# Quad groups of four, a first part without additions between its gathers, and a last layer taken block by block

## What was changed

Quads are reduced in groups of four instead of two (16 groups of the whole part become 8), and a piece of the tower stands behind each group from the second on. In the first part GpSimd issues gathers without `halve` and `fold` between them; the transposes wait for the gathers themselves, VectorE sums the gathered rows in one instruction, and the loads of the kernel matrices are paced by ScalarE's copies of the transposes. In the tail, the two blocks of turned sums are transposed and copied one by one, ScalarE's copies of the other blocks of z are put between its last sums, layer 1 of the last part takes each block as it comes, and layer 2 begins with the first three chunks of h1.

```diff
--- before.py
+++ after.py
@@ -56,7 +56,7 @@
 NE = len(EVEN)
-GROUP = 2
+GROUP = 4
 NG = NE // GROUP
@@ -122,11 +122,11 @@
     for _n, _e in enumerate((("h1", 0), ("h1", 1), ("h1", 2), ("h1", 3), ("h2", 0), ("h2", 1), ("y", 0))):
-        BEHIND[_q, 2 * GROUP * (_n + 1) + GROUP - 1] = [(_e[0], _q - 1, _e[1])]
+        BEHIND[_q, GROUP * (_n + 1) + GROUP - 1] = [(_e[0], _q - 1, _e[1])]
     for _a in range(0, STAGES, 2):
...
 ORDER = [e for q in range(NQ) for s in range(NE) for e in AHEAD.get((q, s), []) + BEHIND.get((q, s), [])]
-ORDER += [("xsum", NQ - 1, 0), ("t", NQ - 1, 0)]
+ORDER += [("xsum", NQ - 1, 0)] + [("t", NQ - 1, _b) for _b in range(ZB)]
 PLACE = {e: n for n, e in enumerate(ORDER)}
@@ -210,6 +210,7 @@
         LAST = NQ - 1
+        FIRST_K = STAGES * GATHERS
@@ -232,20 +233,25 @@
             def halve(k):
...
                 pool.wait_ge(gather_landed[k % IN_FLIGHT], (k // IN_FLIGHT + 1) * 16)
-                if k >= GATHERS:
-                    pool.wait_ge(x_folded, (k - GATHERS) // 2 + 1)
+                if k < FIRST_K:
+                    return
+                if k >= FIRST_K + GATHERS:
+                    pool.wait_ge(x_folded, (k - GATHERS - FIRST_K) // 2 + 1)
                 nc.gpsimd.tensor_tensor(x_half[:, t, f, :], at[:, 0:D // 2], at[:, D // 2:D], ALU.add).then_inc(x_halved, 1)
...
                 G, t = divmod(j, TILES)
-                pool.wait_ge(x_halved, 2 * j + 2)
-                if t == 0 and G >= GR:
+                if 2 * j < FIRST_K:
+                    return
+                pool.wait_ge(x_halved, 2 * j + 2 - FIRST_K)
+                if t == 0:
                     pool.wait_ge(x_summed, G - GR + 1)
@@ -260,7 +266,10 @@
                     pool.wait_ge(tr_filled, place_of_stage(q - 1, a))
-                    pool.wait_ge(x_halved, (G - GR + 1) * GATHERS)
+                    if q == 1:
+                        pool.wait_ge(x_summed, G - GR + 1)
+                    else:
+                        pool.wait_ge(x_halved, (G - GR + 1) * GATHERS - FIRST_K)
                     if a // COLS in LAST_TURNED[q - 1]:
@@ -284,7 +293,7 @@
-                    sp.wait_ge(x_halved, 5 * (n - 2))
+                    sp.wait_ge(tr_kept, 3 * (n - 2) // 2)
                 sp.dma_start(k_sb[:, at:at + size, :], kmat[:, at * P:(at + size) * P].rearrange("p (d n) -> p d n", n=P)).then_inc(k_loaded[n], 16)
@@ -333,6 +342,10 @@
                 nc.scalar.activation(z_sb[:, q % 2, ZTURNED:ZTURNED + ZB, :], tr[:, 0:ZB, :], ACT.Copy).then_inc(tr_kept, 1)
+            def keep_block_of_turned(q, b):
+                act.wait_ge(tr_filled, place("t", q, b))
+                nc.scalar.activation(z_sb[:, q % 2, ZTURNED + b, :], tr[:, b, :], ACT.Copy).then_inc(tr_kept, 1)
@@ -381,11 +394,14 @@
                     sums_due(q * NS + s)
-            for step in range(NQ * NS, NQ * NS + max(SUM_BEHIND)):
+            sums_due(NQ * NS)
+            keep_sums_of_x(LAST)
+            keep_z(LAST, NB - 1)
+            sums_due(NQ * NS + 1)
+            keep_block_of_turned(LAST, 0)
+            for step in range(NQ * NS + 2, NQ * NS + max(SUM_BEHIND)):
                 sums_due(step)
-            keep_z(LAST, NB - 1)
-            keep_sums_of_x(LAST)
-            keep_turned(LAST)
+            keep_block_of_turned(LAST, 1)
@@ -409,7 +425,14 @@
                 G = q * STAGES + a
-                dve.wait_ge(x_folded, (G + n) * TILES)
+                if q == 0:
+                    for landed in gather_landed:
+                        dve.wait_ge(landed, (G + n) * GATHERS // IN_FLIGHT * 16)
+                    nc.vector.tensor_reduce(z_nat[:, 0, :, 2 * a:2 * a + 2],
+                                            gathered[:, :, G % GR, :].rearrange("p t (f n) -> p t f n", n=D),
+                                            axis=AX.X, op=ALU.add).then_inc(x_summed, 1)
+                    return
+                dve.wait_ge(x_folded, (G + n - STAGES) * TILES)
                 if q >= 2 and a == 0:
@@ -437,8 +460,11 @@
                 p, first = q * NS + STEP_OF[q]["turned", i], COLS * TURNED[c][0]
-                if t == 0:
-                    dve.wait_ge(x_halved, (q * STAGES + first + COLS) * GATHERS)
+                if t == 0 and q == 0:
+                    for landed in gather_landed:
+                        dve.wait_ge(landed, (first + COLS) * GATHERS // IN_FLIGHT * 16)
+                elif t == 0:
+                    dve.wait_ge(x_halved, (q * STAGES + first + COLS) * GATHERS - FIRST_K)
                 dve.wait_ge(step_done, p + 1)
@@ -494,7 +520,11 @@
                 G, n = q * STAGES + a, STAGES_AT_ONCE[q]
-                pe.wait_ge(x_halved, (G + n) * GATHERS)
+                if q == 0:
+                    for landed in gather_landed:
+                        pe.wait_ge(landed, (G + n) * GATHERS // IN_FLIGHT * 16)
+                else:
+                    pe.wait_ge(x_halved, (G + n) * GATHERS - FIRST_K)
                 free_tr("x", q, a)
@@ -521,8 +551,16 @@
-            def layer2(n, to):
-                for c in range(H1 // P):
+            def sums_of_block(q, b):
+                last_of_block = TURNED_OF_BLOCK * (b + 1) * TILES
+                pe.wait_ge(summed_act, 2 * (q * NTA + sum(not v for v in BY_VECTOR[:last_of_block])))
+                pe.wait_ge(summed_dve, q * NTD + sum(BY_VECTOR[:last_of_block]))
+                for t in range(TILES):
+                    last = nc.tensor.transpose(tr[:, b, t * P:(t + 1) * P], z_turned[:, q % 2, t, b * P:(b + 1) * P], ident[:])
+                last.then_inc(tr_filled, 1)
+            def layer2(n, to, chunks=range(H1 // P)):
+                for c in chunks:
                     last = nc.tensor.matmul(to, w2_sb[:, c, n * P:(n + 1) * P], h1_sb[:, c, :],
@@ -540,6 +578,8 @@
                     sums_of_x(q)
+                elif what == "t" and q == LAST:
+                    sums_of_block(q, n)
                 elif what == "t":
@@ -620,19 +660,32 @@
             fill("xsum", LAST, 0)
-            pe.wait_ge(dense_loaded[LAST % 2], 16 * (LAST // 2 + 1))
+            fill("t", LAST, 0)
+            def layer1_of_last(blocks, begin, end):
+                for n in range(H1 // P):
+                    done = layer1(LAST, n, m_ps[:, n // 2, n % 2, 0:QB], blocks, begin, end)
+                    if end:
+                        done.then_inc(h1_summed, 1)
             pe.wait_ge(z_kept, NQ * NB - 1)
             pe.wait_ge(prod_ready, NQ * NS)
-            for n in range(H1 // P):
-                layer1(LAST, n, m_ps[:, n // 2, n % 2, 0:QB], range(NB - 1), True, False)
-            fill("t", LAST, 0)
-            pe.wait_ge(tr_kept, place("t", LAST, 0))
+            layer1_of_last(range(NB - 1), True, False)
+            pe.wait_ge(dense_loaded[LAST % 2], 16 * (LAST // 2 + 1))
+            pe.wait_ge(tr_kept, place("xsum", LAST, 0))
             pe.wait_ge(z_kept, NQ * NB)
-            for n in range(H1 // P):
-                layer1(LAST, n, m_ps[:, n // 2, n % 2, 0:QB], range(NB - 1, NZ), False, True).then_inc(h1_summed, 1)
+            layer1_of_last((NB - 1, ZSHORT), False, False)
+            fill("t", LAST, 1)
+            layer1_of_last((ZTURNED,), False, False)
+            pe.wait_ge(tr_kept, place("t", LAST, 1))
+            layer1_of_last((ZTURNED + 1,), False, True)
+            pe.wait_ge(h1_ready, H1 // P - 1)
+            for n in range(H2 // P):
+                layer2(n, m_ps[:, 2, n, 0:QB], range(H1 // P - 1))
             pe.wait_ge(h1_ready, H1 // P)
             for n in range(H2 // P):
-                layer2(n, m_ps[:, 2, n, 0:QB]).then_inc(h2_summed, 1)
+                layer2(n, m_ps[:, 2, n, 0:QB], (H1 // P - 1,)).then_inc(h2_summed, 1)
             pe.wait_ge(h2_ready, H2 // P)
...
             layer3(tr[0:1, 0, :]).then_inc(y_summed, 1)
```

## The program it belongs to

```python
e = jnp.stack([tbl_0[ids[:, 0]], ..., tbl_31[ids[:, 31]]], axis=1)   # (2048, 32, 64)
II, JJ = np.triu_indices(32, k=1)                                    # 496 pairs
z = jnp.sum(e, axis=-1)
outer = jnp.einsum('bpd,pde,bpe->bp', e[:, II, :], kernels, e[:, JJ, :])
h = jnp.concatenate([z, outer, dense_ctx], axis=1)                   # 544 wide
h = jnp.maximum(h @ W_top1 + b_top1, 0.0)                            # 512
h = jnp.maximum(h @ W_top2 + b_top2, 0.0)                            # 256
y = h @ W_top3                                                       # 1
```

## The kernel as it stood

| what | before |
|---|---|
| median of three runs | 1199.46 us |
| profiled execution: its time, its span | 1199.34 us, 1197.5 us |
| mean granted TensorE clock (share of full speed) | 0.872 |
| busy, share of the span: TensorE, VectorE, ScalarE, GpSimd | 74%, 60%, 58%, 56% |
| chain that ended last: PE; another core or an unknown queue; issue; ACT | 54%; 16%; 10%; 9% |
| PE waits for GpSimd's `x_half` before the transposes of L501 | 41.8 us in 8 waits |
| PE waits for VectorE's `turned_dve` before L569 | 91.6 us in 22 waits |

### Its profile

How to read it: one execution, slowest core, us unless ns; L and a number is a source line. 1 busy time by engine, 2 the same in 40 slices (tenths; PEclk the granted TensorE clock), 3 DMA queues, 4 the chain that set the end, 5 groups by cost and what they waited for, 6 DMA issues and landing times.

```text
span 1197.5 us, 20937 instructions
## 1 busy us (share of the span) xinstructions
PE 892.0 (74%) x5904; PEld 483.3 (40%) x5904; DVE 722.1 (60%) x684; ACT 695.4 (58%) x5281; POOL 676.4 (56%) x1286
## 2 busy tenths in 40 slices
PE   0566668668785779777797777976779768797997
PEld 0332334334443345343353433533435334454554
DVE  0265458446774458654685554945659447686892
ACT  0054459446583477734586454944558555586885
POOL 7888863884248751686707856088451885334000
PEclk9797788979897699978898887988789978898999
DMA  4531100110001100010000100011000110000000
GB/s 133 163 119 23 22 19 9 23 23 13 7 14 23 21 14 6 16 23 18 19 2 19 23 15 17 2 23 23 12 16 4 23 23 15 11 9 12 2 1 1
DMA packets 19971, 28.77 MB, mean 24 GB/s; under 512 B 8968, under 2 KB 9616, under 8 KB 18960
## 3 DMA queue, kind: packets, MB, share of 16 engines
q0 software_dynamic: 16384, 16.81, 7.2%
q1 hardware_dynamic: 3472, 10.63, 2.6%
HBM read 27.40 MB, written 0.01 MB: 23 GB/s over the span
## 4 chain that ended last, share of the span: by engine, by line
PE 54%; another core or an unknown queue 16%; issue 10%; ACT 9%; DVE 7%; POOL 3%; DMA 1%; DVEq 0%; POOLq 0%
PE m_ps L569 17%; PE m_ps L585 14%; PE acc L599 9%; ACT turned_act L361 8%; PE tr L520 5%; PE tr L526 2%; DVE turned_act L455 2%; POOL gathered L267 2%; DVE prod L433 2%; PE m_ps L571 2%; PE tr L501 2%; DVE turned_dve L455 2%; ACT x_t L313 1%; DVE z_turned L463 1%
## 5 line engine op out<-in xcount | busy, mean ns | idle before, releaser
L267 POOL DMA_INDIRECT gathered<-in_tbl,idx x512 | 490.1, 957 | 403.9 <-PE tr L507 238.1
L361 ACT ACTIVATE turned_act<-turned_act 128x64 f32<-128x64 f32 x2560 | 612.5, 242 | 70.2 <-DVE turned_act L455 44.7
L361 ACT ACTIVATION_READ_ACCUMULATOR turned_act<-turned_act 128x1 f32 x2560 | 483.4, 189 | 3.1 <-issue 2.7
L569 PE MATMUL m_ps<-x_t,k_sb 64*128 64x256 f32 x1024 | 309.0, 427 | 192.3 <-DVE turned_dve L455 91.6
L433 DVE TENSOR_TENSOR prod<-m_ps,x_t 128x1024 f32<-128x1024 f32 x256 | 312.1, 1219 | 137.6 <-PE m_ps L571 79.1
L585 PE MATMUL m_ps<-k_sb,x_t 64*128 64x512 f32 x1024 | 295.0, 649 | 52.7 <-DVE prod L433 30.5
L569 PEld LDWEIGHTS m_ps<-x_t,k_sb 64*128 64x128 f32 x1024 | 197.2, 205 | 334.3 <-issue 199.6
L571 PE MATMUL m_ps<-x_t,k_sb 64*128 64x256 f32 x1024 | 311.1, 428 | 0.3 <-issue 0.3
L455 DVE TENSOR_TENSOR turned_act<-m_ps,gathered 128x1024 f32<-128x1024 f32 x160 | 194.9, 1219 | 78.5 <-remote 36.5
L455 DVE TENSOR_TENSOR turned_dve<-m_ps,gathered 128x1024 f32<-128x1024 f32 x96 | 117.3, 1222 | 189.6 <-remote 122.9
L571 PEld LDWEIGHTS m_ps<-x_t,k_sb 64*128 64x128 f32 x1024 | 196.7, 205 | 0.6
(11 more groups left out here) (33 smaller groups left out, 217.4 us busy)
## 6 DMA issues: line engine op xcount, KB each, us to landing
gathered<-in_tbl,idx POOLq DMA_INDIRECT x512
k_sb<-in_kmat SPq DMA_DIRECT2D x7, 1024.0 KB, 4.8
w_sb<-in_w SPq DMA_DIRECT2D x1, 1280.0 KB
k_sb<-in_kmat SPq DMA_DIRECT2D x2, 256.0 KB, 3.3
k_sb<-in_kmat SPq DMA_DIRECT2D x1, 512.0 KB
w_sb<-in_w SPq DMA_DIRECT2D x1, 512.0 KB
idx<-in_ids SPq DMA_DIRECT2D x1, 256.0 KB, 2.7
z_sb<-in_dense_t SPq DMA_DIRECT2D x8, 16.0 KB
```

The source lines that it names most:

```text
L267: nc.gpsimd.indirect_dma_start(out=gathered[:, t, G % GR, f * D:(f + 1) * D], out_offset=None, in_=tables[2 * (STAGES - 1 - a) + f], in_of ...
L361: last = nc.scalar.activation(row, row, ACT.Copy, accum_out=z_turned[:, q % 2, t, 16 * c + n:16 * c + n + 1])
L569: nc.tensor.matmul(m_ps[:, p % MR, 0, n * QB:(n + 1) * QB], k_sb[0:D, at + n, :], x_t[0:D, slot(q, a0), :], start=True, stop=True)
```

## Forecast, written ahead of the run

GpSimd's gathers were taken to bound the start, VectorE beside TensorE the middle (TensorE alone at low clock), work behind the last sums the tail; 8, 4 and 7 us sum to 19 us, giving 1180 us, range 1162 to 1193.

## Measured

New time over old: 1.0237, so slower.

The changed kernel takes 1227.43 us (median of ten runs, 1222.79 to 1236.49) against 1200.61 us before: a ratio of 1.0237, with a 95% interval of 1.0206 to 1.0268. The profiled execution took 1222.04 us, its span is 1220.2 us.

A forecast was written before the change was run, and what follows sets the result against it.

The forecast's parts named there:

- The start: First part, paced by GpSimd: 31 chained gathers without additions save 8 to 12 us, VectorE's longer sums return about 2; counted 8 us.
- The rival: Longer blocks cost some 3 us in each of seven parts and unexplained stalls grow: 1206 us; chance of slower 0.06.
- The middle: Reductions in groups of four: 64 fewer switches spare TensorE 22 us, but VectorE is nearly as busy; counted 4 us.
- a block of about 5 us against three buffered steps: Middle: reduction plus tower piece, about 5 us, against three buffered steps of 1.22 us, starves VectorE more.
- The tail: After the last sums: layer 1 and layer 2 work moves ahead or under ScalarE's work, copies give some back; counted 7 us.
- the overlap of layer 1: Tail: two of layer 1's four blocks move ahead or under ScalarE's work, 4.3 us.
- that of layer 2: Tail: three of layer 2's four chunks move ahead or under ScalarE's work, about 2.5 us.

## Review

### Why the prediction was wrong

The forecast was 1180 us, 19 us faster; measured were 1227.43 us, 27 us slower than 1200.61. The main cause is the first part: without the additions GpSimd issues a gather every 1.25 us, and under such a stream TensorE, ScalarE and VectorE fall into a crawl of some 50 us: between 60 and 110 us TensorE began 23 matmuls instead of 224, and where TensorE and ScalarE moved they got one instruction every 0.70 us between them. This is shown by the kernel that differs from the changed one only in idle additions on constants between these gathers: it took 1194.19 us, 33 us less, and had no crawl.

- **The start, 8 us gained by gathers 1.1 to 1.25 us apart: the step that failed.** The pace came (1.25 us), and the transposes of the eighth stage (two tables each, 16 in a part) began at 49.1 us instead of 55.3, a gain of 6.2. Then the other engines lost more than that: the transposes of the first part's sums, which mark its end, came at 213.1 us instead of 195.0. The sum took a faster producer as a gain and gave the engines beside it no price for its stream. With the first part's edits alone in the old kernel the time was 1222.75 us, 2.2% above the 1199.04 us beside it; with all but these edits it was 1201.7 us. The gain exists: with the gathers paced to 1.55 us and the additions off the data's path, the first part ended at 185.2 us, 9.8 us early.
- **The rival, 1206 us, of longer blocks that cost 3 us in each of seven parts and stalls that grow as the gathers crowd together.** Slower had a chance of 0.06. Its second half is the nearest to what happened, and its sign was there before the change: 16% of the old chain stood under an unknown releaser, with waits of VectorE of up to 6.3 us while gathers ran. Its size was missed, as the crawl took 50 us in one piece; and whether those short stalls and the crawl are the same thing is not shown. Of its first half only the loss in the last part, 8.0 us, is clear.
- **The middle, 4 us gained by half as many switches: wrong in sign.** The seven parts behind the first took 10.5 us more (988.9 against 978.4), 8.0 of it in the last part. The switches did get cheaper by what was counted: one reduction of 32 matmuls takes 1.86 us where two of 16 took 2.00, and the slower turned step of 1.06 us comes half as often. But with the tower pieces right behind the groups the last part took 114.7 us instead of 106.7, and in its stretch without gathers VectorE was busy for 33.88 of 40 us instead of 36.15. With the pieces moved two quads away it was busy for 37.25, and on one and the same chip the last part fell from 107.8 and 110.3 us to 103.3. The text had named this (a block of about 5 us against three buffered steps) and priced it too low; whether the length of the block does it, or the PSUM tile that the pieces share with x, was not separated.
- **The tail, 7 us: near in size, with the overlap of layer 1 as forecast, that of layer 2 missing, and some luck.** From the transposes of the last part's sums to the end 18.2 us went by instead of 24.1, 5.9 less. TensorE's first 24 matmuls of layer 1 now run beside ScalarE's last sums (from 1203.9 us, while the sums last to 1207.9), so that 3.82 us of the sums stand on the chain instead of 7.75; the forecast had 4.3 us from this. Layer 1 itself holds 7.36 us of the chain (5.18 and 2.18) instead of 8.66; in the old kernel its first 2.9 us ran at a granted clock of 0.50, in the changed one all of it at 1.00, which was not forecast. Layer 2, from which 2.5 us were to come, gained nothing: it holds 3.30 us instead of 3.73, but ScalarE's activations ahead of it 1.35 us instead of 0.48.

Why the engines crawl is open: no run shows which resource they take turns for. A resource that only VectorE and GpSimd share would not do, since TensorE and ScalarE crawl as well. The Trainium skill (SBUF — State Buffer, "SBUF: two separate sides") says that of the engines' SBUF ports only the pair shared by GpSimd and VectorE causes contention, and that TensorE and ScalarE never wait there; by that rule the 0.70 us turns of TensorE and ScalarE are not a matter of those ports. The records look like engines that get their instructions one at a time, but that was only argued. The Trainium skill (Runtime: NRT & Kernel Launch, "Instruction fetch mechanics") says that instructions come in blocks of 16 KiB over a DMA queue of the sequencer's own and that this is mostly hidden; of the profile's two instruction queues one agrees on the block (47 packets, 0.77 MB) and the other moves 8 KB a packet (68 packets, 0.56 MB), and no run here shows whether the crawl is in the fetch. From 59 to 90 us, in the crawl, no packet of these queues stands in the trace, against three in the kernel before; as few instructions began in that stretch, this does not decide it.

### What to carry to other kernels

Work that looks like waste between indirect gathers may be what lets the other engines run: when additions are taken out of a gather loop, look first at what TensorE and ScalarE do in that stretch, and at "issue" and "remote" idle time in all engines at once. Keep the pace (here 1.5 us a gather in the mean brought no crawl, though short stalls stayed, and 1.32 brought it) or break the stream: bursts of eight with pauses of 2 to 4 us brought none, twelve in a row did. And when reductions are gathered into longer blocks, do not put the next long block right behind them if a third engine lives from a few buffers.

### What the runs showed of the hardware that was not expected

- The crawl has a bound and a memory: none at a gather every 1.55 us, all of it at 1.32, and once begun it went on with gathers 1.5 us apart, for 18 us in the changed kernel and for 26 us in the one whose gathers came in bursts of eight, behind the last burst. In the changed kernel it faded between 109 and 113 us, after GpSimd itself had stood still for 2.5 us (106 to 108.6) and as it issued its last gather for 20 us (at 110.4); in the other it ended with the gathers still running. What ends it is not shown.
- The kernel before took 1199 us on one chip and 1037 us on another. The parts differ where gathers run: parts two to seven took 143 to 148 us each on the first chip with an idle addition in every gap of the first part, and 122 to 126 us on the second with one in every second gap, which is the same code from the second part on. On the first chip 16 to 18% of each chain stands under an unknown releaser, on the second 4 to 5%. The last part, mostly without gathers, differs less (113 to 115 us and 108 to 110, with the pieces behind the groups). What the second chip does better was not tried.
